# A decoder layer with retrieved experts: ScalarE writes one gated in head and the residual into PSUM ahead of TensorE's products

**Profile.** One profiled execution on the slowest core, in us unless ns is written; L12 is line 12 of the kernel. 1 busy time (PEld: TensorE's weight loads), 2 busy tenths in 40 slices (PEclk: granted clock), 3 DMA queues, 4 the chain that ended last, 5 costly groups with the idle time before them and its releaser, 6 DMA issues. The chain is left out here.

```text
span 2524.8 us, 41365 instructions
## 1 busy us (share of the span) xinstructions
PE 2377.8 (94%) x12820; PEld 1323.0 (52%) x12820; DVE 2022.1 (80%) x5701; ACT 1245.3 (49%) x3124; POOL 1259.0 (50%) x1718
## 2 busy tenths in 40 slices
PE   7889999999999999999989799999999999999985
PEld 4456666665666665665655344444444444444432
DVE  4466777677766777667764499999999999999998
ACT  2266676666666776667666133333333333333332
POOL 1133333333333333333332367777777777777772
PEclk9999999999999999999999999999999999999998
DMA  3144555455454555445457789999999999999996
GB/s 113 45 129 129 149 154 160 123 142 164 137 154 123 149 159 159 124 141 161 135 162 248 266 334 395 393 386 387 389 389 383 393 397 389 388 387 389 386 378 273
DMA packets 292745, 622.49 MB, mean 247 GB/s; under 512 B 162352, under 2 KB 163376, under 8 KB 292528
## 3 DMA queue, kind: packets, MB, share of 16 engines
q0 software_dynamic: 83968, 438.34, 45.6%
q1 hardware_dynamic: 173760, 80.84, 12.1%
q10 hardware_dynamic: 34800, 100.68, 11.8%
HBM read 577.80 MB, written 142.61 MB: 285 GB/s over the span
## 5 line engine op out<-in xcount | busy, mean ns | idle before, releaser
L1061 ACT ACTIVATE in_rows<-scores,nmx 128x512 f32<-128x512 f32 x512 | 373.1, 729 | 116.7 <-DVE nmx L1252 113.2
L1602 PE MATMUL l_bank<-fold,xn_tf 128*128 128x512 f32 x960 | 421.6, 593 | 0.0
L1067 ACT COPY in_rows<-t_bank 128x512 f32<-128x512 f32 x512 | 298.8, 584 | 217.1 <-PE t_bank L718 216.2
L625 POOL TENSOR_TENSOR added<-mask_add,band 128x136 f32<-128x136 f32 (+1 forms) x512 | 246.8, 484 | 258.1 <-DVE nmx L1252 256.8
L1568 POOL DMA_INDIRECT in_rows<-rows_in,rows_now x248 | 296.1, 1194 | 147.2 <-DVE hid L1841 81.0
L1579 POOL DMA_INDIRECT out_rows<-rows_out,rows_now x256 | 266.4, 1041 | 136.6 <-PE out_ps L1648 54.7
L718 PE MATMUL t_bank<-ident,in_rows 128*128 128x128 f32 x2048 | 319.1, 281 | 9.8 <-ACT in_rows L1034 5.1
L718 PEld LDWEIGHTS t_bank<-ident,in_rows 128*128 128x128 f32 x2048 | 237.3, 143 | 170.9 <-issue 101.4
L686 PE MATMUL a_bank<-fold 128*128 128x256 f32 (+1 forms) x1024 | 302.8, 440 | 16.4 <-ACT fold L982 6.9
L1602 PEld LDWEIGHTS l_bank<-fold,xn_tf 128*128 128x128 f32 x960 | 182.7, 190 | 229.3 <-issue 229.3
L1850 DVE CUSTOM_DVE_ANT_0 out_rows<-out_rows,hid 128x1024 f32<-128x1024 f32 x256 | 299.7, 1216 | 2.4 <-ACT hid L1727 2.4
(11 more groups left out here) (217 smaller groups left out, 4145.6 us busy)
## 6 DMA issues: line engine op xcount, KB each, us to landing
rows_in<-in_in_b_dram ACTq DMA_DIRECT2D x16, 2048.0 KB, 8.5
rows_out<-in_out_a_dram ACTq DMA_DIRECT2D x16, 2048.0 KB, 8.9
rows_in<-in_in_a_dram ACTq DMA_DIRECT2D x16, 1024.0 KB, 8.3
rows_out<-in_out_b_dram ACTq DMA_DIRECT2D x16, 1024.0 KB, 5.6
rel_scratch<-rel_pad SPq DMA_DIRECT2D x16, 640.0 KB, 3.2
band<-rel_scratch SPq DMA_DIRECT2D x512, 20.0 KB, 2.6
prob_scratch<-in_rows SPq DMA_DIRECT2D x512, 20.0 KB, 2.0
near<-prob_scratch SPq DMA_DIRECT2D x64, 156.1 KB, 3.2
```

Of the source, the lines that this page charges most:

```text
L625: nc.gpsimd.tensor_tensor(added[:, s % 2, lo:hi], mask[:, lo:hi], band[:, group % 2, g, lo - first:hi - first], ALU.add).then_inc(added_re ...
L1061: nc.scalar.activation(prob_tile(s % PSLOTS), scores[:, s % 2, :], ACT.Exp, bias=nmx[:, s:s + 1], scale=-1.0, accum_out=lsum[:, s:s + 1]). ...
L1067: nc.scalar.copy(prob_t[:, n // HPT % 2, n % HPT, :, :].rearrange("p k q -> p (k q)"), bank[:]).then_inc(t_emptied, 1)
L1602: ins = nc.tensor.matmul(l_bank[c % 2][:], xn_t[:, k, :], fold[:, k, c * BANK:(c + 1) * BANK], start=(k == 0), stop=(k == KD - 1))
```

**Starting point.**

| what | value |
|---|---|
| profiled execution | 2526.88 us, span 2524.8 us |
| TensorE busy over the span | 2377.8 us (94%) |
| VectorE busy over the span | 2022.1 us (80%) |
| ScalarE busy over the span | 1245.3 us (49%) |
| GpSimd busy over the span | 1259.0 us (50%) |
| expert stage | from about 1440 us to the end |
| TensorE / VectorE busy, 1900 to 2100 us | 198.18 / 197.04 of 200 us |
| granted TensorE clock, 1500 to 2300 us | 1.00 (the upper level, 2.4 GHz) |

**Reference program.**

```python
def _L0_ffn_ref(x, Wq, keys, W_in, W_out, in_a, in_b, out_a, out_b):
    ...
    scores, pk = lax.top_k(all_scores, TOPK)            # TOPK = 1
    indices = jnp.take_along_axis(all_indices, pk, axis=-1)
    A_in = in_a[indices]      # 512 numbers
    B_in = in_b[indices]      # 1024
    A_out = out_a[indices]    # 1024
    B_out = out_b[indices]    # 512
    gate = jax.nn.relu(scores)
    hidden = x @ W_in.T
    lin = jnp.einsum('bnd,bnhkd->bnhk', x, A_in) * gate
    hidden = hidden + jnp.einsum('bnhk,bnhkd->bnd', lin, B_in)
    hidden = jax.nn.gelu(hidden, approximate=False)
    out = hidden @ W_out.T
    lout = jnp.einsum('bnd,bnhkd->bnhk', hidden, A_out) * gate
    out = out + jnp.einsum('bnhk,bnhkd->bnd', lout, B_out)
    return out
# the layer's last line adds the result to the normalised-and-restored residual:
    x = x + _L0_ffn_ref(_layernorm(x, axis=-1), ...)
```

**Modification.** One in head (`SEED`, head 0) leaves VectorE's sums, except in round 0: ScalarE writes its gated b row into `hid_ps` one round ahead, and TensorE's dense in product adds to what is there (`start=False`). Its row is gathered, and its dot product made, one round ahead too.
On the out side ScalarE writes the residual straight into `out_ps`, and the dense out product adds to it; ScalarE scales out head 0 in SBUF, VectorE sums the other seven, and the diagonal product on TensorE is gone. The dense out product waits for each copied half of the hidden by itself. One priming product into `out_ps` is added ahead of the rounds. The block of the attention pass ends without GpSimd's drain.

```diff
-        block = ctx.enter_context(nc.Block())
+        block = ctx.enter_context(nc.Block(no_gpsimd_drain=True))
...
-    FREE_OUT = 3
-    PE_OUT = (HEADS - 1,)
-    VE_OUT = tuple(h for h in range(HEADS) if h not in PE_OUT)
+    SEED, VE_HEADS, PE_HEADS = early.VE_HEADS[0], early.VE_HEADS[1:], early.PE_HEADS
+    SCALED, SUM_OUT = 0, tuple(range(1, HEADS))
+    FREE_OUT = len(SUM_OUT) - 4
...
                 if r > 0 and not nothing_after(r, 1):
                     pick(r + 1)
-                for n, h in enumerate((*PE_OUT, *VE_OUT)):
-                    if h in PE_OUT:
-                        wait(pool, out_filled, r)
+                    pool.wait_ge(hid_seeded, r)
+                    pool.wait_ge(picked, r + 2)
+                    gather_in(r + 1, 1 - odd, SEED)
+                for h in (SCALED, *SUM_OUT):
+                    if h == SCALED:
+                        wait(pool, out_scaled, r)
...
             def dense_in(r):
...
-                wait(pe, in_b_used, (r - 1) * len(VE_HEADS) + 1)
+                wait(pe, hid_seeded, r)
...
-                                               start=(k == 0), stop=False, skip_group_check=True)
+                                               start=(r == 0 and k == 0), stop=False, skip_group_check=True)
...
             def dense_out(r):
-                pe.wait_ge(ht_emptied, len(h_bank) * (r + 1))
-                wait(pe, res_ready, r)
+                pe.wait_ge(out_seeded, r + 1)
...
                 for k in range(KF):
-                    nc.tensor.matmul(out_ps[:], hid_t[:, k, :], w_out[:, k, :], start=(k == 0), stop=False,
-                                     skip_group_check=True)
-                pe.wait_ge(diag_out_ready, r + 1)
-                for i, h in enumerate(PE_OUT):
-                    ins = nc.tensor.matmul(out_ps[:], diag_out[:, i, :], out_b[:, h, :], start=False,
-                                           stop=(h == PE_OUT[-1]), skip_group_check=True)
+                    if k % PER == 0:
+                        pe.wait_ge(ht_emptied, len(h_bank) * r + k // PER + 1)
+                    ins = nc.tensor.matmul(out_ps[:], hid_t[:, k, :], w_out[:, k, :], start=False, stop=(k == KF - 1),
+                                           skip_group_check=True)
                 ins.then_inc(out_filled, 1)
...
+            def seed_hidden(r):
+
+                gate_in(r, SEED)
+                act.wait_ge(in_b_used, summed_in(r - 1, 0) if r > 1 else 1)
+                act.wait_ge(lin_gated, product_at(r, SEED))
+                nc.scalar.activation(hid_ps[:], in_b[:, SEED, :], ACT.Copy,
+                                     scale=lin[:, SEED:SEED + 1]).then_inc(hid_seeded, 1)
...
             def gates_out(r):
-                for n, h in enumerate(VE_OUT):
-                    gate_out(r, len(PE_OUT) + n, h)
+                wait(act, out_b_used, r * len(SUM_OUT))
+                for h in (SCALED, *SUM_OUT):
+                    gate_out(r, h, h)
+                    if h == SCALED:
+                        wait(act, out_b_used, (r - 1) * len(SUM_OUT) + 1 if r > 0 else 0)
+                        act.wait_ge(lout_gated, r * HEADS + 1)
+                        nc.scalar.activation(scaled[:], out_b[:, SCALED, :], ACT.Copy,
+                                             scale=lout[:, SCALED:SCALED + 1]).then_inc(out_scaled, 1)
...
             def residual(r, slot):
...
-                nc.scalar.activation(x_res[:], xn[:, slot, :], ACT.Identity, bias=mean,
-                                     scale=deviation).then_inc(xres_made, 1)
+                nc.scalar.activation(out_ps[:], xn[:, slot, :], ACT.Identity, bias=mean,
+                                     scale=deviation).then_inc(out_seeded, 1)
...
+            def product_seed(r, slot):
+                dve.wait_ge(xn_loaded[slot], 16 * filled(r, slot))
+                dve.wait_ge(lin_gated, product_at(r - 1, SEED))
+                product_in(r, slot, SEED)
+
             def products_in(r, slot):
...
+                if r > 0 and not nothing_after(r, 1):
+                    product_seed(r + 1, (slot + 1) % RING)
```

More of the change, by code:

```diff
@@ L680, in _ @@
             pool.wait_ge(fold_stored, 16 * SETS)
+            pool.wait_ge(stats_kept, 2 * B)
         @block.tensor
@@ L1446, in expert_pass @@
         w_out = sb("w_out", [P, KF, D])
-        x_res, res = (early.x3[:, i, :] for i in range(2))
+        scaled, res = (early.x3[:, i, :] for i in range(2))
         x3_stored = early.x3_stored
@@ L1467, in expert_pass @@
         w_out_loaded = sem("w_out_loaded")
-        xres_made = sem("xres_made")
+        out_primed = sem("out_primed")
+        out_seeded = sem("out_seeded")
+        out_scaled = sem("out_scaled")
+        hid_seeded = sem("hid_seeded")
         xt_filled = sem("xt_filled")
@@ L1504, in filled, with product_at, summed_in @@
             return (r - slot) // RING + 1
+        def product_at(r, h):
+            first = PE_HEADS if r == 0 else (SEED, *PE_HEADS)
+            return r * HEADS + [*first, *([SEED] if r == 0 else []), *VE_HEADS].index(h) + 1
+        def summed_in(r, i):
+            return r * len(VE_HEADS) + i + 2
         def place_in(h, odd):
@@ L1523, in load_tokens @@
                 wait(sp, in_a_used, (r - RING + 1) * HEADS)
-                wait(sp, xres_made, r - RING + 1)
+                wait(sp, out_seeded, r - RING + 1)
                 sp.wait_ge(x3_stored, 16 * (r // TT + 1))
@@ L1557, in pick, with gather_in @@
                                         ALU.min).then_inc(picked, 1)
+            def gather_in(r, odd, h):
+                nc.gpsimd.indirect_dma_start(
+                    in_rows[:, place_in(h, odd), :], None, rows_in,
+                    bass.IndirectOffsetOnAxis(rows_now[:, r % RING, h:h + 1], 0)).then_inc(
+                        in_loaded[place_in(h, odd)], 16)
             def gathers(r, odd):
@@ L1566, in gathers @@
                     else:
[L1567 to L1571, removed]
+                        wait(pool, in_b_used, summed_in(r - 1, n - len(PE_HEADS)))
+                    gather_in(r, odd, h)
                 if r > 0 and not nothing_after(r, 1):
                     pick(r + 1)
-                for n, h in enumerate((*PE_OUT, *VE_OUT)):
-                    if h in PE_OUT:
-                        wait(pool, out_filled, r)
+                    pool.wait_ge(hid_seeded, r)
[4 more added lines that the diff above has]
+                        wait(pool, out_scaled, r)
                     else:
-                        wait(pool, out_b_used, (r - 1) * len(VE_OUT) + n - len(PE_OUT) + 1)
+                        wait(pool, out_b_used, (r - 1) * len(SUM_OUT) + SUM_OUT.index(h) + 1)
                     nc.gpsimd.indirect_dma_start(
@@ L1586, in _ @@
                     pick(1)
+                    pool.wait_ge(in_b_used, 1)
+                    pool.wait_ge(picked, 2)
+                    gather_in(1, 1, SEED)
         @block.tensor
@@ L1670, in _ @@
             dense_in(0)
+            nc.tensor.matmul(out_ps[:], ident[:], w_in[:, 0, 0:D], start=True, stop=True,
+                             skip_group_check=True).then_inc(out_primed, 1)
             turn_tokens(2, 2)
@@ L1692, in similarities, with gate_in @@
                     nc.scalar.copy(sims[:, c * BANK:(c + 1) * BANK], l_bank[c % 2][:]).then_inc(sims_emptied, 1)
-            def gate_in(r, n, h):
-                act.wait_ge(in_a_used, r * HEADS + n + 1)
+            def gate_in(r, h):
+                act.wait_ge(in_a_used, product_at(r, h))
                 nc.scalar.activation(lin[:, h:h + 1], lin_dot[:, h:h + 1], ACT.Copy,
@@ L1707, in diagonals @@
                 act.wait_ge(picked, r + 1)
-                for n, h in enumerate(PE_HEADS):
-                    gate_in(r, n, h)
-                act.wait_ge(lin_gated, r * HEADS + len(PE_HEADS))
+                for h in PE_HEADS:
+                    gate_in(r, h)
+                act.wait_ge(lin_gated, product_at(r, PE_HEADS[-1]))
                 for i, h in enumerate(PE_HEADS):
@@ L1715, in gates_in @@
             def gates_in(r):
-                wait(act, in_b_used, r * len(VE_HEADS))
-                for n, h in enumerate(VE_HEADS):
-                    gate_in(r, len(PE_HEADS) + n, h)
-            def gates_out(r):
-                for n, h in enumerate(VE_OUT):
-                    gate_out(r, len(PE_OUT) + n, h)
+                wait(act, in_b_used, summed_in(r - 1, len(VE_HEADS) - 1) if r > 0 else 0)
+                for h in VE_HEADS if r > 0 else (SEED, *VE_HEADS):
+                    gate_in(r, h)
+            def seed_hidden(r):
[4 more added lines that the diff above has]
+                                     scale=lin[:, SEED:SEED + 1]).then_inc(hid_seeded, 1)
+            def gates_out(r):
+                wait(act, out_b_used, r * len(SUM_OUT))
[6 more added lines that the diff above has]
+                                             scale=lout[:, SCALED:SCALED + 1]).then_inc(out_scaled, 1)
```

(60 more changed lines are left out.)

3 lines of the change are left out of this document (removed).

**Outcome.** Faster: a run takes 1.7% less time than it did.

The changed kernel takes 2485.42 us (median of 4 runs, 2476.53 to 2487.48) against 2526.49 us for the kernel before on the same chip: a ratio of 0.9828, 95% interval 0.9812 to 0.9844, or 41 us (1.7%) less, with the interval well clear of 1. Measured again beside the later experiments it took 2484.97 us, ratio 0.9836 (0.9819 to 0.9853).

What follows compares the result with a forecast made beforehand. TensorE was taken to bound the kernel, its period falling from 33.71 to 32.55 us. Steady rounds 35 us, plus 4 for the last two, less 3 for imperfect overlap: 2529 - 36 = 2493 us, range 2482 to 2510.

Steps and rivals of the forecast that it cites:

- the diagonal product: Last TensorE product of an expert round, holding it until the next group; removing it was to save 0.86 us a round.
- the gap ahead of the out product: TensorE's idle time each round, waiting for both copies of the turned hidden; starting after the first was to save 0.30 us.
- The first term: Removing TensorE's last diagonal product from each expert round, claimed to save 0.86 us a round.
- The second: Removing TensorE's wait for both hidden copies before the out product, claimed to save 0.30 us a round.
- its missing sum: VectorE loses one 1024-element sum per round, net about 1.2 us, going from about 33.2 to 32.0 us, under TensorE.
- The seed: ScalarE's write of the next hidden, about 1.1 us after VectorE's first sum, fitting within a 3.4 us similarities chunk.
- The prediction's way to the slow side: Seed row lands late, VectorE waits about 2 us a round, period 34.0 us, time about 2538 us; chance of slower 0.03.
- DMA fits: DMA must carry 13.1 MB in 32.55 us, 403 GB/s; a full stretch reached 418, so it fits narrowly.
- The steady part: Expert stage: about 30 rounds times 1.16 us saved, giving 35 us.
- imperfect overlap: Allowance of 3 us taken off the summed savings.
- The last two rounds: End of the expert stage, run serially; to save 1.3 + 0.9 us each, 4 us.
- The drain: GpSimd's drain at the end of the attention block; leaving it out should give nearly nothing.

**Why the prediction was right.**

**The period.** The prediction took TensorE for the limit, with a round of 33.71 us, and subtracted the diagonal product (0.86 us) and the gap ahead of the out product (0.30 us). The round measures 32.42 us. TensorE's shorter round is the main cause of the result: 28 rounds at 1.28 us less account for 36 of the 43 us between the two profiled spans. The first term was exact: with the wait for both halves put back the period is 32.85 us, and 33.71 - 32.85 = 0.86. The second was sized too small: that wait is worth 0.42 us a round, not the 0.30 us of idle time in its row. Measured from start to start, the out product comes 0.40 us sooner behind the group ahead of it once the first copied half is enough (0.58 instead of 0.98 us).

**VectorE has to give way too.** The prediction had VectorE at 33.2 us before and 32.0 us after its missing sum, just below TensorE; in the changed kernel it was busy for 197.56 of 200 us, which is 32.0 us of a round. With the out side of the change alone (no diagonal product at the end, residual in PSUM, VectorE's sums as many as before) the period was 33.30 us, VectorE busy for 199.58 of 200 us, and the kernel took 2504.94 us. With the in side alone (one sum fewer on VectorE) the period stayed at 33.71 us and the kernel took 2522.41 us. So neither half earns its part: 0.41 us and 0.00 us a round alone, 1.28 us together. With one head's products taken from TensorE, VectorE's own floor showed at 31.95 us, close to the 32.0 us forecast.

**The seed meets its deadline, narrowly.** The prediction had the seed, 1.1 us of ScalarE, fit behind VectorE's first sum and into the 3.4 us of a similarities chunk. It did: ScalarE had written the next hidden's first head, in 1.12 us, 0.73 us ahead of the start of the product that adds to it. With the seed moved behind ScalarE's copy of the last similarities chunk, which itself waits for TensorE, the kernel took 2572.28 us, slower than before the change: TensorE waited 2.23 us a round, and in 12 of 28 rounds its granted clock then fell to 0.50. The prediction's way to the slow side was a late row rather than a late write. In the steady rounds no row came late, with landings of 14.1 us in the median; in round 1 the seed row did, once.

**DMA fits, more narrowly than thought.** The prediction set 403 GB/s against a stretch at 418 GB/s. The changed kernel moves 404 GB/s and never waits for it in the steady rounds. But a stretch's peak is not a sustained rate: with work taken from both compute engines DMA moved 417 GB/s over 100 us while the rows landed later and later, and then 406 to 412 GB/s, at a period of 32.2 us on average with VectorE waiting for rows (2463.04 us for the kernel). With one of sixteen gathers left out as well it held 30.71 us (2426.19 us).

**The sum.** 36 us were forecast, taken off the 2529 us of the three runs known then, and 41 measured, against 2526.49 us. The steady part came to 36 us, where 35 had been set and 3 taken off for imperfect overlap; nothing overlapped imperfectly. That the 35 comes so close is in part luck: 30 rounds were counted where 28 run at the period, and 1.16 us each where 1.28 us were saved.

The last two rounds gave 4.1 us in the two profiles, where 4 had been set for VectorE's sum (1.3) and the diagonal product (0.9) in each. Part of this is luck too. They took 64.6 us before and 60.5 us after, but 61.2 to 62.4 us in three other profiles with the same last two rounds, which would be 2.2 to 3.4 us. With the out side alone they took 64.4 us, and with the in side alone 67.2 us (there one dense product took 10.18 instead of 7.10 us), so the two savings did not show up one by one as the forecast adds them.

What was missed is the entry into the expert stage: 6.4 us between the end of the attention stage and round 2's heads. The drain had been put at nearly nothing. Put back into the changed kernel it costs 6.5 us up to round 0's heads (21.9 instead of 15.4 us), 4.7 of them longer idling of GpSimd. Round 0 was then 3.4 us shorter, because round 1's seed row, queued behind eight gathers, holds that round anyway. The medians showed no cost (2482.88 us). Once that row was gathered earlier, the drain cost about 7 us (6.8 us in the profiles: 4.9 of idling, and a first dense product of 8.99 instead of 7.11 us).

**What to carry to other kernels.**

Where two engines are nearly level, weigh a change by the larger of the two new loads and not by the work removed from one: each half of this change was worth little, and the whole was worth 1.28 us a round. Before seeding a PSUM bank from ScalarE, compare the seed's end with the start of the product that adds to it, on the timeline; here it had 0.7 us to spare, and one place later in ScalarE's list made 2572 us out of 2485. And when the steady state is full, look at its two ends: moving one gather at the start and two heads' dot products at the end brought the median to 2469.59 us, the fastest of the kernels here that leave nothing out.

**What the runs showed of the hardware.**

- TensorE added to values that ScalarE had written to PSUM, in 31 rounds of the hidden and 32 of the residual, with `start=False` and one priming product into the bank ahead of the rounds. The Trainium skill, "PSUM — Partial Sum Buffer", "The four PSUM rules", says that ScalarE's and VectorE's writes neither set nor clear the bits that decide between adding and overwriting; the kernel relies on this: a TensorE product has written each bank once, and no product with `start=True` follows. No run here left the priming out.
- A wait of 2.23 us in each round of 35 to 37 us was followed by a granted clock of 0.50 in 12 of 28 rounds (8.80 instead of 7.03 us for 16 records). In the run with work taken from both engines there were waits of up to 1.9 us a round, and the granted clock of 1900 to 2100 us was 1.00.
- Where the gathers of rows of 6 KB fell behind, they moved 417 GB/s over 100 us at first and 406 to 412 later, while 4 us stretches reach 426. Before this limits the round, the pressure shows in the landings of the in rows: 12.7 us before the change, 14.1 after, 18.0 where VectorE waits for them.
- GpSimd's drain at the end of the block took 12.8 us on its queue in the kernel before, where GpSimd idled for 13.32 us between the stages; put back into the changed kernel it took 10.7 us and lengthened the idling by 4.7 us, from 7.17 to 11.91.
